# The first loads of a field-fusion kernel, shared between two DMA queues

### What does this kernel compute?

```python
x_not = jnp.take(field_vectors, not_idx, axis=1)            # 512 x 2 x 1024
t = jnp.tanh(jax.nn.relu(x_not @ Wn1 + bn1) @ Wn2 + bn2)    # Wn1, Wn2: 1024 x 1024
iv = field_vectors.at[:, not_idx, :].set(t)
def pair_fuse(pairs, W1, b1, W2, b2):                       # W1: 2048 x 1024
    v = jnp.concatenate([jnp.take(iv, pairs[:, 0], axis=1),
                         jnp.take(iv, pairs[:, 1], axis=1)], axis=-1)
    return jax.nn.relu(v @ W1 + b1) @ W2 + b2
and_out = pair_fuse(and_pairs, Wa1, ba1, Wa2, ba2)          # two pairs
or_out = pair_fuse(or_pairs, Wo1, bo1, Wo2, bo2)            # one pair
```

### What was edited?

Four loads at the start (the first two weight pairs of block (0, 0), and the first halves of the two negated fields), and the weight pairs of blocks (1, 0) and (1, 1), were each issued whole, as four quarters of 32 partitions, by one queue. Now SP issues the two lower quarters of each, and ACT the two upper ones. SP issues its half of the first weight pair ahead of its register load. ACT reads the two field numbers into registers of its own, and issues its halves of the two fields and of the second weight pair ahead of its first computation; its halves of blocks (1, 0) and (1, 1) follow the `w_hi` of pairs 0 and 1, ahead of their `x_hi`.

```diff
-    def load_half(eng, field, half, to, landed):
+    def load_half(eng, field, half, to, landed, quarters=range(NQ)):
-        for i in range(NQ):
+        for i in quarters:
...
-    def load_spread(eng, w, row0, k, cols, fill):
-        for i in range(NQ):
+    def load_spread(eng, w, row0, k, cols, fill, quarters=range(NQ)):
+        for i in quarters:
...
+    def load_block(eng, m, k, p, quarters=range(NQ)):
+        load_spread(eng, wn1, *block_rows(0, k, p), half_cols(m), FILLS[0, (m, k), p], quarters)
+    LOWER, UPPER = (0, 1), (2, 3)
+    def first_columns(eng, negated, n, quarters):
+        load_half(eng, negated[n], 0, not_land[2 * n], not_landed[2 * n], quarters)
+    def first_sums(eng, p, quarters):
+        load_block(eng, 1, 0, p, quarters)
+        load_block(eng, 1, 1, p, quarters)
...
     def _(sp):
+        load_block(sp, 0, 0, 0, LOWER)
         registers = Fields(sp)
         negated = registers.load(not_idx, 2)
-        load_half(sp, negated[0], 0, not_land[0], not_landed[0])
-        load_block(0, 0, 1)
-        load_half(sp, negated[1], 0, not_land[2], not_landed[2])
+        first_columns(sp, negated, 0, LOWER)
+        load_block(sp, 0, 0, 1, LOWER)
+        first_columns(sp, negated, 1, LOWER)
         for p in range(2):
-            load_block(1, 0, p)
-            load_block(1, 1, p)
+            first_sums(sp, p, LOWER)
         load_half(sp, negated[1], 1, not_land[3], not_landed[3])
...
     def _(act):
...
-        load_spread(act, wn1, 0, 0, half_cols(0), FILLS[0, (0, 0), 0])
+        load_block(act, 0, 0, 0, UPPER)
+        negated = Fields(act).load(not_idx, 2)
+        first_columns(act, negated, 0, UPPER)
+        load_block(act, 0, 0, 1, UPPER)
+        first_columns(act, negated, 1, UPPER)
...
                         w_hi(n, raw_of(layer, step, p), layer == 1)
+                    if n < 2:
+                        first_sums(act, n, UPPER)
                     x_ready(layer, step, p)
                     x_hi(n, columns(layer, member, step, p))
```

More of the change, by code:

```diff
@@ L294, in raw_free @@
                 sp.wait_ge(w_lo_ready, fill.before)
-        def load_block(m, k, p):
-            load_spread(sp, wn1, *block_rows(0, k, p), half_cols(m), FILLS[0, (m, k), p])
         def load_weights(layer, step, p):
@@ L325, in field_half @@
             load_half(sp, fields[s - 2], half, landing(s, half), half_landed[s, half])
+        load_block(sp, 0, 0, 0, LOWER)
         registers = Fields(sp)
         negated = registers.load(not_idx, 2)
-        load_half(sp, negated[0], 0, not_land[0], not_landed[0])
-        load_block(0, 0, 1)
-        load_half(sp, negated[1], 0, not_land[2], not_landed[2])
+        first_columns(sp, negated, 0, LOWER)
+        load_block(sp, 0, 0, 1, LOWER)
+        first_columns(sp, negated, 1, LOWER)
         for p in range(2):
-            load_block(1, 0, p)
-            load_block(1, 1, p)
+            first_sums(sp, p, LOWER)
         load_half(sp, negated[1], 1, not_land[3], not_landed[3])
         for p in range(2):
-            load_block(0, 1, p)
+            load_block(sp, 0, 1, p)
         load_half(sp, negated[0], 1, not_land[1], not_landed[1])
```

### Where does the old version spend its time?

One profiled execution on the slowest core, in us unless ns is written; L12 is line 12 of the kernel. 1 busy time (PEld: TensorE's weight loads), 2 busy tenths in 40 slices (PEclk: granted clock), 3 DMA queues, 4 the chain that ended last, 5 costly groups with the idle time before them and its releaser, 6 DMA issues.

```text
span 505.6 us, 5942 instructions
## 1 busy us (share of the span) xinstructions
PE 493.9 (98%) x2134; PEld 400.7 (79%) x2134; DVE 370.5 (73%) x379; ACT 224.0 (44%) x265; POOL 73.9 (15%) x107
## 2 busy tenths in 40 slices
PE   8979999999999999999999999999999999999995
PEld 3667788888878888888888888888888888888884
DVE  4899989657689645665686769665787778886654
ACT  2345466655456635344554536423323263433430
POOL 6000001112000064995250000000000000000000
PEclk9999999999999999999999999999999999999998
DMA  7999207997621799797797326944233295233423
GB/s 158 226 225 214 55 25 175 274 236 131 158 84 41 179 228 220 114 150 111 169 228 185 83 84 133 195 112 105 83 106 102 84 217 157 83 93 116 113 55 83
DMA packets 73645, 70.69 MB, mean 140 GB/s; under 512 B 10592, under 2 KB 49552, under 8 KB 73616
## 3 DMA queue, kind: packets, MB, share of 16 engines
q1 hardware_dynamic: 65184, 57.17, 48.1%
q0 software_dynamic: 7680, 12.61, 15.2%
q10 hardware_dynamic: 752, 0.53, 0.4%
HBM read 68.19 MB, written 2.10 MB: 139 GB/s over the span
## 4 chain that ended last, share of the span: by engine, by line
PE 82%; DVE 8%; DMA 3%; SPq 3%; issue 1%; ACT 1%; DVEq 0%; ACTq 0%
PE acc L994 82%; DMA w_raw<-in_L_rec_Wn 2%; DVE x_lo L702 2%; SPq L287 1%; DVE tiles L659 1%; DMA tiles<-in_L_rec_Wn 1%; DVE w_lo L694 1%; SPq L255 1%; DVE w_lo L697 1%; SPq L125 1%; DVE tiles L972 1%; DVE tiles L968 1%; DVE tiles L748 0%; DVE tiles L752 0%; DVE tiles L728 0%
## 5 line engine op out<-in xcount | busy, mean ns | idle before, releaser
L994 PE MATMUL acc<-x_hi,w_hi 128*128 128x512 f32 x704 | 273.6, 390 | 4.3 <-DVE w_lo L697 2.7
L994 PE MATMUL acc<-x_lo,w_hi 128*128 128x512 f32 x704 | 274.0, 389 | 0.2 <-DVE x_lo L702 0.2
L994 PE MATMUL acc<-x_hi,w_lo 128*128 128x512 f32 x704 | 273.9, 389 | 0.0
L994 PEld LDWEIGHTS acc<-x_hi,w_hi 128*128 128x128 f32 x704 | 132.0, 188 | 35.3 <-issue 8.3
L994 PEld LDWEIGHTS acc<-x_lo,w_hi 128*128 128x128 f32 x704 | 132.1, 188 | 27.9 <-issue 0.6
L994 PEld LDWEIGHTS acc<-x_hi,w_lo 128*128 128x128 f32 x704 | 132.1, 188 | 27.5
L702 DVE TENSOR_TENSOR x_lo<-tiles,x_hi 128x1024 fp32r<-128x1024 f32 x68 | 82.9, 1219 | 23.1 <-ACT x_hi L555 20.0
L555 ACT CAST x_hi<-tiles 128x1024 fp32r<-128x1024 f32 (+1 forms) x68 | 71.3, 1049 | 57.7 <-PE acc L994 37.1
L549 ACT CAST w_hi<-w_raw 128x1024 fp32r<-128x1024 f32 x39 | 40.9, 1049 | 81.0 <-PE acc L994 78.9
L697 DVE TENSOR_TENSOR w_lo<-w_raw,w_hi 128x1024 fp32r<-128x1024 f32 x39 | 47.6, 1220 | 37.4 <-ACT w_hi L549 37.4
L547 ACT CAST w_hi<-w_raw 128x512 fp32r<-128x512 f32 x48 | 27.4, 619 | 55.9 <-PE acc L994 54.3
(11 more groups left out here) (68 smaller groups left out, 171.6 us busy)
## 6 DMA issues: line engine op xcount, KB each, us to landing
tiles<-in_r_field_vectors SPq DMA_DIRECT2D x48, 256.0 KB, 7.7
w_raw<-in_L_rec_Wo SPq DMA_DIRECT2D x64, 128.0 KB, 2.9
w_raw<-in_L_rec_Wa SPq DMA_DIRECT2D x60, 128.0 KB, 3.1
landing<-in_r_field_vectors SPq DMA_DIRECT2D x24, 256.0 KB, 5.5
w_raw<-in_L_rec_Wa POOLq DMA_DIRECT2D x48, 128.0 KB, 7.9
w_raw<-in_L_rec_Wa SPq DMA_DIRECT2D x8, 512.0 KB, 3.8
w_raw<-in_L_rec_Wo SPq DMA_DIRECT2D x8, 512.0 KB, 3.8
tiles<-in_L_rec_Wn SPq DMA_DIRECT2D x24, 128.0 KB, 6.8
```

The source lines that it names most:

```text
L994: return nc.tensor.matmul(banks[:, b, :], w[:, b * P:(b + 1) * P], x_tile, start=start, stop=stop, skip_group_check=True)
```

### What were the times without the change?

| | |
|---|---|
| time, median of 3 runs (lowest, highest) | 507.56 us (507.29, 508.73) |
| time of the profiled execution | 507.78 us |
| its span, first to last instruction | 505.6 us |
| TensorE busy in the span | 493.9 us (98%) |
| VectorE / ScalarE / GpSimd busy | 370.5 / 224.0 / 73.9 us |
| mean granted TensorE clock | 0.996 |
| read from memory | 68.19 MB |

### What did the forecast say?

TensorE was taken to bound the kernel, idle for loads only at the start. Blocks 0.5 to 2 us later, less up to 1.3 for faster queues, were summed to +0.7 us: 508.3 us, range 506.0 to 510.3.

### Did it help?

New time over old: 0.9953, so close to no change.

The kernel took 505.75 us (median of 6 runs, 505.33 to 506.02) against 507.84 us before (median of 6 runs, 507.29 to 508.73). The ratio is 0.9953, with a 95% interval of 0.9940 to 0.9967: faster by about 2.1 us. The profiled execution took 505.68 us; its span is 503.9 us, against 505.6 us before.

A forecast was written before the change was run, and what follows sets the result against it.

The forecast's parts named there:

- The step that failed: Loads up to pair 2's weight blocks: sharing issues moves no bytes faster, DMA engines being full (1.02 at 236 GB/s, 1.11 at 220).
- The allowance for two queues: Loads at the start: two queues might move 8% more over the 17 us, landing the blocks up to 1.3 us earlier.
- 0.5 to 2 us later, less up to 1.3: Landing of the weight blocks VectorE adds for pair 2: later by 0.5 to 2 us, less up to 1.3 for faster queues.
- The strongest way to the other side: Two queues lift the rate 15%, blocks land some 2 us earlier, 505.6 us; faster by over 0.3% had chance 0.25.
- The later start: Start of the kernel: SP's early weight issues delay its field loads about 0.9 us, ACT's halves about a microsecond later still.
- SP's queue would run ahead of ACT's half of the first sums: First sums' loads: SP's queue reaches blocks needed later while ACT's half waits in its own queue; no separate size given.
- The bound on the gain: TensorE's waits at the start, 0.8 us for x_hi, 0.5 for x_lo, 2.7 for pair 2's w_lo: at most some 4 us.
- only pair 2's start counts: TensorE's first pairs: pair 0 starts a little later, but the wait ahead of pair 2 shrinks by as much.

### Why was the prediction wrong?

**Main cause.** Both halves of the partitions are written at a time. In the change SP's queue writes partitions 0 to 63 and ACT's 64 to 127, and from 18 to 22 us 346 GB/s move instead of 231. The weight blocks that VectorE adds for pair 2 are there almost when it gets to them: its wait for them falls from 2.13 to 0.26 us, and pair 5 of TensorE starts 1.8 us sooner. That is 1.8 of the 2.1 us; the rest lies outside the span of the instructions and is not owed to the loads' rate. The runs show that the destinations set the rate: with the two queues sent through the same half of the partitions together the rate was 216 GB/s while both were in the lower half and 208 while both were in the upper one, and the time 509.27 us; with the same rows read in the same order but written to opposite halves (a kernel for its time alone, since its rows stand in wrong partitions) it was 333 and 349 GB/s, and the time 506.67 us. One queue going through the quarters in the order 0, 2, 1, 3, nothing else changed, took 506.12 us. One queue issuing everything in the changed order took 508.03 us, so neither the order nor the early first weights bring the gain. The Trainium skill, page "SBUF — State Buffer", section "Door 1: The DMA port swizzle", says that 32 or 64 partitions of one half reach 8 of the 16 ports, for about 218 GB/s; the 216 and 208 GB/s with both queues in one half agree. The Trainium skill, same page, section "Can I just issue two DMAs to hit both halves?", answers no, with 6% more measured; here two queues on opposite halves moved 346 GB/s where one queue had moved 231, and the measurement decides.

**The step that failed** was the one that said sharing the issues does not move the bytes faster, because the DMA engines are already full, with a share of 1.11 at 220 GB/s. The share told how long the engines were occupied, not how much they could move: it is 106% at 346 GB/s and 109% at 231. The allowance for two queues, up to 8% more, was far too small: from 18 to 22 us the gain was 50% (346 against 231), and from 8 to 24 us, adding up the stretches of the busy times, 290 GB/s against 223, or 30%. So the blocks came 1.8 us sooner (22.28 against 24.08 us), where 0.5 to 2 us later, less up to 1.3, had been forecast. The strongest way to the other side was stated with 15% more and 505.6 us; its time was near, but the gain in rate that it took was half of the one measured, so the nearness is partly luck.

**The later start**, forecast at about 0.9 us for SP's fields and a microsecond more for ACT's, was sized in part rightly. The fields' first issue moved from 4.81 to 5.53 us on SP (forecast 5.7) and ACT's came at 5.88 us, 0.35 us later and not a microsecond. The hole in the transfers is real, 90 GB/s from 6 to 7 us. But the first field's landing moved by 0.5 us only, and VectorE with it. That SP's queue would run ahead of ACT's half of the first sums was right: SP had moved its half of pair 2's blocks by 19.2 us, ACT by 21.1. At the higher rate that still was in time.

**The bound on the gain**, some 4 us of waits of TensorE, was right as a bound, but the forecast that only pair 2's start counts left out VectorE. VectorE's own sum gives the 1.8 us: 0.52 us later start, 2.24 us less waiting (0.37 + 2.13 - 0.26), together 1.72 us, against 1.80 us measured at the w_lo of pair 2. Behind its first transposes VectorE now has hardly any idle time to lose, so no more was to be had from the loads behind the first field. The first field's landing itself, with which VectorE begins at 12.72 us, is still on the chain.

**What was not foreseen and cost nothing:** TensorE waits 2.0 us ahead of pair 0, and its granted clock is 0.50 (1.2 GHz) from 16 to 18 us and 0.65 on average from 18 to 20. With two more warm-up products the clock stayed at 1.00, and the time was 505.52 us, within the spread of the change's: VectorE's work set pair 5's start there (44.45 us, against 44.64 in the change).

**What stays open:** opposite halves were not always enough. With only the weight blocks of pairs 2 and 3 shared between the queues, and the first loads left as before (508.83 us), SP wrote lower and ACT upper quarters from 21 to 24 us, yet the two moved only 246 to 252 GB/s. They were at the blocks of different pairs there; but around 20 us the kernel with the exchanged destinations also read the blocks of different pairs, at 333 to 349 GB/s, so that alone does not explain it. And with both queues sent through the same half together, the rate rose only slowly while they crossed into different halves: 217 GB/s from 20 to 21 us, 242 and 281 in the next two. What else the high rate needs is not shown.

### What carries over to other kernels?

When loads cover a quarter or a half of the partitions, look at which partitions are being written at the same moment: give the two queues opposite halves, or let neighbouring loads of one queue alternate between them, and then read the GB/s, since opposite halves did not bring the high rate in every stretch here. A DMA share of 1 says that the engines are occupied, not that the rate is the highest; compare the GB/s with another stretch of the same trace, here a load over all 128 partitions, before calling the engines the limit. And follow a shorter wait to the engine that feeds the bottleneck: it decides how much of the gain arrives.

### What did the runs show of the hardware?

- Two queues writing the same half moved 216 GB/s (both lower) and 208 GB/s (both upper); with the same reads and opposite halves 333 and 349 GB/s. The DMA share was 1.06 to 1.10 in all four stretches.
- Two queues writing opposite halves moved 346 GB/s in the change, but 246 to 252 GB/s for three microseconds in the run with only the weight blocks of pairs 2 and 3 shared.
- A load issued on ACT's queue while SP's held a backlog of 512-byte pieces did not start at once: issued from 16.60 us on, it had moved 0.00 MB by 20 us.
- The granted clock fell to 0.50 behind a wait of TensorE of 2.0 us ahead of pair 0, and stayed at 1.00 behind one of 0.5 us. In the kernel before it stayed at 1.00 behind the 2.7 us ahead of pair 2, so the length of the wait alone does not decide it.
